# Six reorderings in a fused two-layer kernel: bias rows, weight loads, weight pieces, maxima, transpose buffers, unit order

### What is the reference?

```python
# L0_cond: a = x_t @ Wx + b + h @ Wh; i, f, o = sigmoid, g = tanh
#          c = f * c + i * g; h = o * tanh(c)
def _L0_ffn_ref(x, w_gate, w_up, w_down):
    x = act_qdq(x)                                 # scale = max|x| / 32767
    up = act_qdq(x @ lpbq_dequant(w_up).T)         # weights: 4 bits, blocks of 32
    gate = act_qdq(x @ lpbq_dequant(w_gate).T)
    sig = fixed_qdq_u16(jax.nn.sigmoid(gate))
    gate = act_qdq(gate * sig)
    o = act_qdq(gate * up)
    return o @ lpbq_dequant(w_down).T
# L1_cond: h = tanh(h @ Wh + x_t @ Wx + b)
# L1_ffn:  softmax router, top 2 of 8 experts (gelu), and a shared expert
x = x + _L0_ffn_ref(_L0_cond_ref(x, cond_1024, ...), ...)
x = x + _L1_ffn_ref(_L1_cond_ref(x, cond_1024, ...), ...)
```

### What was edited?

1. The bias rows of VectorE's preparation come before the low weight parts, and 14 transposes of the identity stand between TensorE's bias products and its first input products, which wait for the second low part.
2. The gate weights are loaded ahead of the last chunk of `x`; waits for `x` chunks and weights are set at the turn that first reads each.
3. Where a turn has one weight piece, its transpose, copy and low half come one step later.
4. The gate maximum is spread behind the first block of up products, not the third. VectorE's up maxima run three blocks ahead of the gated blocks. The columns of the last two maxima are reduced earlier.
5. The second layer's input has four split buffers for its first pairs, not two.
6. The units of the experts are rotated so that the empty ones come first, with four more steps of the table.

```diff
+UP_LEAD = 3
-PIECE_AT = {1: ((0, 2, 4, 4, 5, 6),), ...}
+PIECE_AT = {1: ((0, 2, 4, 5, 6, 7),), ...}
...
+        X2_AT = (2048, 2560, 3072, 3584)
+        x2h = [tmp[:, at:at + 256].bitcast(F16) for at in X2_AT]
...
+        PREP_B, PREP_X = 15, 19
...
+            sp.dma_start(wn[:, 0:IT, :], a["L0_ffn_w_gate"]...).then_inc(d_ffn[0], 16)
             load_x(4)
-            sp.dma_start(wn[:, 0:IT, :], a["L0_ffn_w_gate"]...).then_inc(d_ffn[0], 16)
...
-            pe.wait_ge(prep_v, PREP_X)
+            pe.wait_ge(prep_v, PREP_B)
             biases(1)
             biases(0)
+            for _ in range(14):
+                pe.transpose(ps[:, 7, 0:P], ident[:, :], ident[:, :])
+            pe.wait_ge(prep_v, PREP_X)
...
-            ffn_pass(IT, (pair_free_v, 0), pair_free_a, maxima=(1,))
+            ffn_pass(IT, (pair_free_v, 0), pair_free_a, maxima=(1,), spread_after=0)
...
             def x2_high(n):
                 act.wait_ge(x2_new, n + 1)
-                if n >= 2:
-                    act.wait_ge(d_x2[(n - 2) % 4], 32 * ((n - 2) // 4 + 1))
+                if n >= 4:
+                    past = n - 4 if n < 6 else n - 2
+                    act.wait_ge(d_x2[past % 4], 32 * (past // 4 + 1))
...
             dve.wait_ge(d_ffn[0], 16)
+            with dve.Fori(1, 4) as i:
+                lstm_turn(i, (i - 1,))
             dve.wait_ge(d_ffn[1], 16)
-            with dve.Fori(1, 1 + LATE) as i:
+            with dve.Fori(4, 1 + LATE) as i:
                 lstm_turn(i, (i - 1,))
...
+            for it in range(UP_LEAD):
+                up_max(it, it)
+            with dve.Fori(0, CH - 1) as cc:
                 for it in range(IT):
-                    p = IT * cc + it
-                    dve.wait_ge(pair_done, BLOCKS + p + 1)
-                    abs_max(maxes[:, 2, ds(p, 1)], pair(it)).then_inc(pair_free_v, 1)
-                    dve.wait_ge(gate_s, p + 1)
-                    dve.tensor_tensor(blk(p), qb[it % 2], sq[it % 2], ALU.mult).then_inc(gated, 1)
-                    dve.wait_ge(gated, p + 3)
-                    abs_max(maxes[:, 3, ds(p, 1)], blk(p)).then_inc(gated_max, 1)
+                    gated_block(IT * cc + it, it)
+                    up_max(IT * cc + it + UP_LEAD, it)
...
+                row(dve.tensor_scalar(lead, end[:, E - 1:E], -1.0, float(UNITS), ALU.mult, ALU.add))
+                row(dve.tensor_scalar(turned, unit, lead, float(UNITS), ALU.is_lt, ALU.mult))
+                row(dve.scalar_tensor_tensor(out=turned, in0=turned, scalar=lead, in1=unit, op0=ALU.subtract, op1=ALU.add))
```

More of the change, by code:

```diff
@@ L64 @@
 LATE = PIECES // 2 - 4
-PIECE_AT = {1: ((0, 2, 4, 4, 5, 6),), 2: ((0, 1, 2, 3, 3, 4), (4, 5, 6, 7, 7, 8))}
+PIECE_AT = {1: ((0, 2, 4, 5, 6, 7),), 2: ((0, 1, 2, 3, 3, 4), (4, 5, 6, 7, 7, 8))}
 REGION = T * N
@@ L193, in mixed_layers @@
         sq = [tmp_u[:, (2 + i) * BLOCK:(3 + i) * BLOCK] for i in range(2)]
-        x2h = [tmp[:, 2048 + 512 * i:2304 + 512 * i].bitcast(F16) for i in range(2)]
-        x2l = [tmp[:, 2304 + 512 * i:2560 + 512 * i].bitcast(F16) for i in range(2)]
+        X2_AT = (2048, 2560, 3072, 3584)
+        x2h = [tmp[:, at:at + 256].bitcast(F16) for at in X2_AT]
+        x2l = [tmp[:, at + 256:at + 512].bitcast(F16) for at in X2_AT]
         bias_rows = tmp[:, 3072:4096]
@@ L299, in mixed_layers @@
         CONSTS = 9
-        PREP_X = 17
+        PREP_B, PREP_X = 15, 19
         PREP0 = 21
@@ L303, in mixed_layers @@
         ROUTE_STEPS = 26
-        TABLE_STEPS = 16 + HALVES
+        lead, turned, real = spare[:, 1570:1571], spare[:, 1572:1572 + UNITS], spare[:, 1612:1612 + UNITS]
+        TABLE_STEPS = 4 + 16 + HALVES
         OUT0 = 16
@@ L308, in mixed_layers, with x2_slot @@
          C_T1, C_T2, C_T3, C_T4, C_R) = range(20)
+        def x2_slot(n):
+            return n if n < 4 else n % 2
         def turns_before(m):
@@ L368, in _ @@
             turn_x(4)
+            sp.dma_start(wn[:, 0:IT, :], a["L0_ffn_w_gate"].rearrange("(q p) c -> p q c", p=P)).then_inc(d_ffn[0], 16)
             load_x(4)
-            sp.dma_start(wn[:, 0:IT, :], a["L0_ffn_w_gate"].rearrange("(q p) c -> p q c", p=P)).then_inc(d_ffn[0], 16)
             turn_x(5)
@@ L411, in _ @@
             for n in range(PAIRS):
+                if n == RNN_FROM:
+                    for early_ in (2, 3):
+                        sp.wait_ge(d_x2[early_], 32)
                 if n >= RNN_FROM - 1 and n - RNN_FROM + 1 < EARLY_PARTS:
@@ L414, in _ @@
                 sp.wait_ge(x2_lo, n + 1)
-                for dst, src in ((xh_t, x2h[n % 2]), (xl_t, x2l[n % 2])):
+                for dst, src in ((xh_t, x2h[x2_slot(n)]), (xl_t, x2l[x2_slot(n)])):
                     sp.dma_start_transpose(dst[:, 2 * n:2 * n + 2, :, :].rearrange("p j k c -> p (j k) c"),
@@ L640, in spread, with ffn_pass @@
                           start=True, stop=True).then_inc(m_all, 1)
-            def ffn_pass(first_piece, free, before_=None, maxima=(), chunk_ready=None):
+            def ffn_pass(first_piece, free, before_=None, maxima=(), chunk_ready=None, spread_after=2):
                 def chunk(cc, first):
@@ L664, in chunk @@
                         mm.then_inc(pair_done, 1)
-                        if first and it == 2:
+                        if first and it == spread_after:
                             for m in maxima:
@@ L1007, in _ @@
             lstm_turn(0, ())
-            for c in range(3, len(X_CHUNKS) - 1):
-                act.wait_ge(d_x[c], 32)
-            with act.Fori(1, 1 + LATE) as i:
+            lstm_turn(1, (0,))
+            act.wait_ge(d_x[3], 32)
+            with act.Fori(2, 4) as i:
+                lstm_turn(i, (i - 1,))
+            act.wait_ge(d_x[4], 32)
+            with act.Fori(4, 1 + LATE) as i:
                 lstm_turn(i, (i - 1,))
@@ L1070, in x2_high @@
                 act.wait_ge(x2_new, n + 1)
-                if n >= 2:
-                    act.wait_ge(d_x2[(n - 2) % 4], 32 * ((n - 2) // 4 + 1))
-                act.activation(x2h[n % 2], xn[:, 2 * n:2 * n + 2, :].rearrange("p t c -> p (t c)"), ACT.Copy).then_inc(x2_hi, 1)
+                if n >= 4:
+                    past = n - 4 if n < 6 else n - 2
+                    act.wait_ge(d_x2[past % 4], 32 * (past // 4 + 1))
+                act.activation(x2h[x2_slot(n)], xn[:, 2 * n:2 * n + 2, :].rearrange("p t c -> p (t c)"), ACT.Copy).then_inc(x2_hi, 1)
             def rnn_tanh(t):
@@ L1256, in bias @@
                                               op0=ALU.mult, op1=ALU.add))
+            dve.wait_ge(d_b, 16 * 10)
+            dve.wait_ge(prep_v, 10)
+            bias(bhi0, brow0, braw0, nlow0)
+            assert n_prep == PREP_B
+            bias(bhi1, brow1, braw1, nlow1)
             for i, (hi, lo, raw, scale) in enumerate(w0_parts()):
@@ L1261, in _ @@
                 if i == 1:
-                    dve.wait_ge(d_b, 16 * 10)
-                    dve.wait_ge(prep_v, 10)
-                    bias(bhi0, brow0, braw0, nlow0)
                     assert n_prep == PREP_X
-            bias(bhi1, brow1, braw1, nlow1)
             assert n_prep == PREP0
@@ L1337, in _, with column_max, spread_max @@
             lstm_turn(7, (LATE + 2, LATE + 3), True)
+            def column_max(n, row, cols):
+                dve.tensor_reduce(colmax[:, n:n + 1], maxes[:, row, 0:cols], AX.X, ALU.max).then_inc(m_col, 1)
             def greatest(n, row, cols):
-                dve.tensor_reduce(colmax[:, n:n + 1], maxes[:, row, 0:cols], AX.X, ALU.max).then_inc(m_col, 1)
+                column_max(n, row, cols)
+                return spread_max(n)
+            def spread_max(n):
                 dve.wait_ge(m_row, n + 1)
@@ L1408, in _, with up_max, gated_block @@
             assert n_step == 9
-            with dve.Fori(0, CH) as cc:
-                for it in range(IT):
-                    p = IT * cc + it
-                    dve.wait_ge(pair_done, BLOCKS + p + 1)
-                    abs_max(maxes[:, 2, ds(p, 1)], pair(it)).then_inc(pair_free_v, 1)
-                    dve.wait_ge(gate_s, p + 1)
-                    dve.tensor_tensor(blk(p), qb[it % 2], sq[it % 2], ALU.mult).then_inc(gated, 1)
-                    dve.wait_ge(gated, p + 3)
-                    abs_max(maxes[:, 3, ds(p, 1)], blk(p)).then_inc(gated_max, 1)
-            dve.wait_ge(pair_free_v, 3 + BLOCKS)
+            def up_max(p, it):
+                dve.wait_ge(pair_done, BLOCKS + p + 1)
+                abs_max(maxes[:, 2, ds(p, 1)], pair(it)).then_inc(pair_free_v, 1)
+            def gated_block(p, it):
+                dve.wait_ge(gate_s, p + 1)
+                dve.tensor_tensor(blk(p), qb[it % 2], sq[it % 2], ALU.mult).then_inc(gated, 1)
+                dve.wait_ge(gated, p + 3)
+                abs_max(maxes[:, 3, ds(p, 1)], blk(p)).then_inc(gated_max, 1)
+            for it in range(UP_LEAD):
+                up_max(it, it)
+            with dve.Fori(0, CH - 1) as cc:
+                for it in range(IT):
+                    gated_block(IT * cc + it, it)
```

(27 more changed lines are left out.)

### Where does the old version spend its time?

One profiled execution on the slowest core, in us unless ns is written; L12 is line 12 of the kernel. 1 busy time (PEld: TensorE's weight loads), 2 busy tenths in 40 slices (PEclk: granted clock), 3 DMA queues, 4 the chain that ended last, 5 costly groups with the idle time before them and its releaser, 6 DMA issues.

```text
span 958.5 us, 28303 instructions
## 1 busy us (share of the span) xinstructions
PE 841.3 (88%) x10512; PEld 640.2 (67%) x10513; DVE 623.4 (65%) x1378; ACT 503.7 (53%) x985; POOL 214.8 (22%) x179
## 2 busy tenths in 40 slices
PE   4789988897799777789787998999898999999993
PEld 4778888887344233234376887777666888888883
DVE  5557666677744699979975755655753565656562
ACT  4546555564544699868764644666642232323230
POOL 1000000000000000000000000576474466556655
PEclk9999999999899999989988999999999999999997
DMA  6941010111000000000004456343547578777864
GB/s 173 162 85 23 16 22 16 23 26 34 1 0 1 0 1 0 0 1 0 0 6 94 112 127 165 114 149 104 181 119 183 78 102 108 99 96 107 100 90 50
DMA packets 122062, 66.31 MB, mean 69 GB/s; under 512 B 90865, under 2 KB 115844, under 8 KB 121990
## 3 DMA queue, kind: packets, MB, share of 16 engines
q1 hardware_dynamic: 106094, 42.01, 21.4%
q0 software_dynamic: 15856, 23.27, 13.3%
q10 hardware_dynamic: 40, 0.01, 0.0%
HBM read 19.20 MB, written 28.27 MB: 50 GB/s over the span
## 4 chain that ended last, share of the span: by engine, by line
PE 62%; DVE 19%; ACT 9%; issue 6%; DMA 2%; SPq 1%; DVEq 1%; POOL 0%; POOLq 0%; ACTq 0%
PE ps L661 12%; PE ps L890 11%; PE ps L907 11%; PE ps L587 6%; PE ps L687 6%; PE ps L781 4%; PE ps L767 3%; PE ps L703 3%; DVE maxes L1395 3%; PE ps L723 2%; ACT big L963 2%; ACT big L957 2%; DVE cstate L1276 2%; DVE big L1279 2%; DVE big L1415 2%
## 5 line engine op out<-in xcount | busy, mean ns | idle before, releaser
L534 POOL DMA_INDIRECT out<-tmp,wt_l x78 | 124.7, 1599 | 95.5 <-issue 55.5
L1175 ACT ACTIVATE tmp<-ps,b_t 128x256 f32<-128x256 f32 x156 | 65.5, 471 | 146.8 <-PE ps L890 146.8
L661 PE MATMUL ps<-xh,wt_h 128*128 (+1 forms) x288 | 111.7, 388 | 31.8 <-DVE maxes L1395 23.5
L488 POOL MEMSET wt_l<- 128x532 f16 x1 | 0.5, 541 | 583.3 <-PE ps L687 583.3
L587 PE MATMUL ps<-big 128*128 128x64 f16 x3072 | 102.7, 194 | 19.0 <-DVE big L1284 15.0
L587 PEld LDWEIGHTS ps<-big 128*128 128x128 f16 x3072 | 95.8, 98 | 28.3 <-DVE big L1284 23.9
L890 PE MATMUL ps<-big 128*128 128x256 f16 x936 | 110.4, 275 | 4.0 <-issue 3.2
L661 PE MATMUL ps<-xl,wt_h 128*128 (+1 forms) x288 | 111.4, 387 | 0.0
L661 PE MATMUL ps<-xh,wt_l 128*128 (+1 forms) x288 | 111.3, 386 | 0.0
L1395 DVE TENSOR_REDUCE maxes<-big x72 | 87.6, 1220 | 35.5 <-ACT big L1035 28.7
L907 PE MATMUL ps<-big 128*128 x936 | 108.4, 273 | 0.0
(11 more groups left out here) (236 smaller groups left out, 1598.3 us busy)
## 6 DMA issues: line engine op xcount, KB each, us to landing
tmp<-in_L_ffn_rw SPq DMA_DIRECT2D x16, 512.0 KB
out<-xn SPq DMA_DIRECT2D x16, 256.0 KB, 4.9
rows<-wt_l POOLq DMA_DIRECT2D x1, 1862.0 KB, 10.8
xn<-in_x SPq DMA_DIRECT2D x2, 768.0 KB, 9.3
out<-tmp,wt_l POOLq DMA_INDIRECT x78, 3.8
big<-in_L_cond_Wx SPq DMA_DIRECT2D x1, 1024.0 KB, 5.4
big<-in_L_cond_Wh SPq DMA_DIRECT2D x1, 1024.0 KB, 7.5
xn<-in_x SPq DMA_DIRECT2D x2, 512.0 KB, 6.6
```

What stands on the lines that cost most here:

```text
L534: pool.indirect_dma_start(out[:, :], bass.IndirectOffsetOnAxis(dst_i[:, at:at + 1], 0), yr[u][:, h * D:(h + 1) * D], None, bounds_check=T ...
L661: mm = pe.matmul(o, w[:, piece, k * P:(k + 1) * P], r[x][:, k, :, :], start=n == 0, stop=n == 5)
L1175: ins = act.activation(hfr[u % 2][:, ht * UROWS:(ht + 1) * UROWS], ps[:, 2 * (u % 2) + b, (ht % 2) * UROWS:(ht % 2 + 1) * UROWS], ACT.Gelu ...
```

### How fast was the old version?

| what | us |
|---|---|
| median of 3 runs (958.5 to 961.13) | 961.03 |
| the profiled execution: time | 960.19 |
| the profiled execution: span in the trace | 958.5 |
| PE busy | 841.3 |
| DVE busy | 623.4 |
| ACT busy | 503.7 |
| POOL busy | 214.8 |

### Did it help?

Run time went down by 1.5%.

The changed kernel takes 944.76 us (median of 4, 942.57 to 947.09) against 960.60 us before (median of 4): 15.8 us less. The ratio on record is 0.9847, 95% interval 0.9822 to 0.9873, which is 14.7 us, between 12.2 and 17.1. The forecast was 944.

What follows compares the result with a forecast made beforehand. The prediction took the six changed places as bound by chains, not throughput. Its terms, 2.4 + 2.5 + 5.5 + 5 + 1 + 3 - 0.5, sum to 18.9 us; taking 17 off gave 944 us, between 937 and 951.

Steps and rivals of the forecast that it cites:

- Weight pieces: TensorE's 6.9 us wait in five turns for the piece VectorE just scaled goes one step later; 5.5 us net of VectorE's later write.
- Gate maximum: VectorE's gate maximum comes about 5 us earlier behind one block; third up block takes back 1.7, fewer reduces return 2.3; 5 taken.
- Last maxima of the pass: The second maximum at the end of the pass, 411.68 to 412.97 us, hides half: 1.0 us.
- Second input: ScalarE waits 3.56 us for a transpose to free its buffer; four buffers remove about 3 us.
- Loads: VectorE's 4.10 us wait for up weights at its second turn; about 2.5 us of it lies on the chain.
- Start: First input products begin at 12.17 us, not 14.54, with bias rows made earlier: 2.4 us; the 14 extra transposes cost zero.
- Units: Four more table steps for the experts' units cost 0.5 us.
- The deduction of 1.9 us: Terms sum to 18.9 us, but only 17 is taken off, as waits move to the next resource.
- The slower outcome: Added loop bodies stall issue in each recurrence turn, later transposes delay every step by 0.4 us: 965 us; slower by over 0.3%: 0.02.

### Why was the prediction right?

The main cause of the 15.8 us: chains got shorter in three places that nothing else covers. The weight pieces are worth 7.0 us, the gate and up maxima 6.4, the buffers of the second layer's input 3.0 to 3.3. The rotation of the units takes 3.3 us back. These sum to about 13 us, and each repeats in the traces of kernels with the same code; where the other 2 to 3 us lie, at the start or in the loads, isn't shown. Gains below are against the kernel before, measured beside each kernel; the changed kernel's is 15.8 us. Point by point:

- **Weight pieces: right, and larger.** Forecast 5.5, measured 7.0: with the old steps alone put back, the five turns took 127.26 us for 120.28, and the kernel gained 9.0 us over the one before (949.3 us). The forecast took the wait (6.9) and subtracted for VectorE's later write. But the four transposes leave the front of the next step's products as well, so a step of 4.79 us became one of 3.12 (1.67 in each turn); the later write costs 0.28 a turn.
- **Gate maximum: right.** Forecast 5 for its parts, measured 5.6. The top comes 4.7 us earlier, 1.55 is paid back since the first gated block waits for the third up maximum (forecast 1.7), and the loop behind it is 2.46 shorter (forecast 2.3). With the early spread alone undone, the first gated block came 3.15 us later and the kernel gained 9.7 us (948.6 us).
- **Last maxima of the pass: right.** Forecast 1.0; from the last gated block to the first product block 9.89 us became 9.14: 0.75.
- **Second input: right.** Forecast 3, measured 3.0 to 3.3. With two buffers put back alone, ScalarE's waits for transposes came back (2.53 and 3.26 us), the second recurrence began 2.96 us later, and the kernel gained 12.1 us (945.6 us).
- **Loads: the mechanism right, the size open.** Forecast 2.5. The wait for the up weights (4.10 us before) is gone, and with the load order put back alone it returned with 3.75 us, and TensorE stood 2.88 us behind it (2.48 before). That kernel gained 12.8 us (944.9 us), but by the ratios on record it differs from the changed one by 0.4 us only, so the total doesn't say. The stretch around the wait takes 13.8 to 15.9 us in five other kernels with the new order, 14.3 in the changed kernel's profiled execution, 17.3 and 18.0 with the old, and TensorE's waits in it that the profile doesn't explain, 1.7 to 3.9 us, vary by as much.
- **Start: the step that failed.** The forecast let the first input products begin 2.4 us earlier, at 12.17 us, when the low weight parts are written, and priced the 14 transposes at zero. It left out that these products also need the transposed `x`, which landed at 13.8 us in the kernel before, 0.7 us before they began. With the new start they begin 0.1 to 0.2 us behind that landing, at 14.1 to 14.7 us in five kernels, where they began at 14.54 before. The first tanh still comes 1.1 to 1.9 us earlier in five kernels than with the old start, because the 48 products take 2.84 to 3.34 us and not 4.59 to 4.70 when TensorE works until just before them. That mechanism isn't in the forecast. With the start put back alone the kernel gained 14.6 us (943.7 us); whether the lead reaches the end isn't shown, since the spread of the stretch behind it, in which the loads run, is larger. In the changed kernel's profiled execution late transfers made the start 2.05 us later than before instead, which may be why that execution is 2.3 us above the median.
- **Units: a term that was missing.** The forecast charged 0.5 us for the table; it is 0.9. It overlooked what the order does at the end: GpSimd's last long wait for landed results now lies at the last unit but one, and the span ends 17.9 us after TensorE's last product instead of 15.5. With the old order put back alone the end took 15.25 us and the kernel gained 19.4 us (938.9 us).
- **The deduction of 1.9 us** "as waits move to the next resource" stood for no named wait. The 2.4 us that the order of the units costs at the end happen to fill its place.
- **The slower outcome** that the forecast named, 965 us if added loop bodies stalled instruction issue in each turn and later transposes delayed every step, didn't come: the five turns became 7.0 us shorter, and the later write costs 0.28 us in one step of each.

So the forecast was right for its main reasons, but that 944 lies within 1 us of the measured 944.76 is in part luck: 1.5 us too little for the weight pieces and 2.8 too little for the cost of the units cancel in part, a deduction of 1.9 without a named wait covers the difference, and 4.9 us of the sum, for the start and the loads, aren't shown in the total.

### What carries over to other kernels?

Where an engine's list holds a side job between two steps of a recurrence, ask what the side job waits for: moving it one step later removes its wait and its own time from the chain, here 1.67 us a turn for a wait of 1.4, less 0.28 for the later write. Before a begin is moved, list all that the first instruction waits for: the products here needed the transposed `x` at 13.8 us as well as the weights at 12.17. Where a maximum over everything gates a pass, let the engine that broadcasts it do no more than one block ahead of it, and fill the first wait of the pass with reduces that the loop would have paid for. Ordered, accumulating stores wait at each boundary between experts here; empty work placed behind the last boundary gives the queue time to catch up, and moving it to the front takes that away (15.25 us from TensorE's last product to the end, against 17.5 to 17.9).

### What did the runs show of the hardware?

- The same down products of the first four pairs took longer in the profiled execution after the change, with the same 3.32 us of idle time in front of them. The windows of before and after (window, length, busy time and count of PE, PEld, DVE, ACT, POOL, then granted clock, DMA share, GB/s):

```profile
483.10:498.50 15.40, 15.36 (x128) 13.23 (x129) 11.75 (x22) 11.14 (x11) 0.00 (x0) 0.90 0.00 1
```

```profile
468.60:485.40 16.80, 16.80 (x128) 13.98 (x129) 11.73 (x22) 11.14 (x11) 0.00 (x0) 0.83 0.00 1
```

  The products turn short (from 0.63 to 0.38 us for two) 2.8 us after the first before, 5.5 to 6.0 us after it in the changed kernel. Both stretches begin at 1.2 GHz and go to 2.4 at different times: the granted clock reads 0.50 over 483.2 to 485.6 us before and over 468.7 to 473.8 after, and 1.00 from 486.2 and from 474.7 on. Why was not tried. It doesn't go with the change: the stretch that holds these products took 82.60 us before, 83.47 in the changed kernel, and 82.59 to 83.78 in the six others.
- In the granted clock of the first 20 us the lower level doesn't show: it reads 1.00 over 48 products of 96 ns as over 48 of 59 ns. There the lengths of equal products tell more than the column.
- While x and the weights load, executions of nearly the same program differ by over 2 us in three steps (13.77 to 15.91). The granted clock over 40 to 60 us differs too: 0.83 before, 0.91 in the changed kernel, 1.00 with the old unit order and with the old start. Differences of that size between kernels need the ledger of stretches, not the total.
